# LoRA rows gathered by DMA, path weights turned on TensorE, six bias accumulations on GpSimd

**Profiler page.** One profiled execution on the slowest core, in us unless ns is written; L12 is line 12 of the kernel. 1 busy time (PEld: TensorE's weight loads), 2 busy tenths in 40 slices (PEclk: granted clock), 3 DMA queues, 4 the chain that ended last, 5 costly groups with the idle time before them and its releaser, 6 DMA issues.

```text
span 466.5 us, 6169 instructions
## 1 busy us (share of the span) xinstructions
PE 445.2 (95%) x1958; PEld 350.3 (75%) x1958; DVE 298.9 (64%) x393; ACT 252.5 (54%) x471; POOL 147.6 (32%) x301
## 2 busy tenths in 40 slices
PE   8999978999898999999999899999989999999992
PEld 7877756788777868777888677788777778878881
DVE  5794999968998385666155766505666741464454
ACT  6644645399875575444761644584164458324331
POOL 2002294021850002631006562101655110186424
PEclk9998989899999999999999999999999999999998
DMA  8480444525564210000003400000330000022002
GB/s 277 180 315 21 147 149 180 197 74 193 167 220 148 84 75 18 0 1 1 1 0 113 158 0 0 0 0 0 135 135 0 0 0 0 1 86 94 1 0 90
DMA packets 11702, 38.04 MB, mean 82 GB/s; under 512 B 1562, under 2 KB 1562, under 8 KB 10660
## 3 DMA queue, kind: packets, MB, share of 16 engines
q1 hardware_dynamic: 11252, 34.67, 21.1%
q10 hardware_dynamic: 432, 3.15, 1.9%
HBM read 33.61 MB, written 4.19 MB: 81 GB/s over the span
## 4 chain that ended last, share of the span: by engine, by line
issue 50%; POOL 19%; PE 17%; DVE 9%; ACT 4%; POOLq 1%; DVEq 0%; ACTq 0%
PE bank L1005 8%; PE bank L1018 6%; POOL root L426 4%; POOL raw L447 3%; DVE bias L787 2%; DVE z_l L781 2%; DVE h_l L781 2%; POOL raw L453 1%; POOL raw L406 1%; POOL var L424 1%; POOL work L411 1%; POOL var L429 1%; POOL corr L425 1%; PE bank L1181 1%; POOL var L428 1%
## 5 line engine op out<-in xcount | busy, mean ns | idle before, releaser
L1005 PE MATMUL bank<-stage_h,z_h 128*128 128x512 f32 x192 | 78.4, 408 | 0.0
L1005 PE MATMUL bank<-stage_h,z_l 128*128 128x512 f32 x192 | 75.5, 393 | 0.0
L1005 PE MATMUL bank<-stage_l,z_h 128*128 128x512 f32 x192 | 75.2, 392 | 0.0
L926 DVE SCALAR_TENSOR_TENSOR work<-bank,rstd,bias 128x512 f32<-128x512 f32 x48 | 36.0, 751 | 53.6 <-PE bank L1005 47.8
L424 POOL TENSOR_TENSOR var<-sumsq,eps_sum 128x2 f32<-128x2 f32 (+1 forms) x33 | 7.8, 237 | 194.8 <-ACT bank L673 194.8
L673 ACT ACTIVATE bank<-work 128x512 f32<-128x512 f32 x64 | 38.4, 599 | 56.4 <-DVE work L922 29.2
L664 ACT ACTIVATE z_h<-bank 128x512 fp32r<-128x512 f32 x48 | 28.6, 596 | 61.5 <-PE bank L1181 61.5
L1005 PE MATMUL bank<-x_h,mb_h 128*128 128x512 f32 x128 | 50.8, 397 | 0.0
L1005 PE MATMUL bank<-x_h,mb_l 128*128 128x512 f32 x128 | 49.9, 390 | 0.0
L1005 PE MATMUL bank<-x_l,mb_h 128*128 128x512 f32 x128 | 49.9, 389 | 0.0
L932 DVE TENSOR_TENSOR z_l<-bank,z_h 128x512 fp32r<-128x512 f32 x48 | 33.1, 691 | 21.5 <-ACT z_h L664 21.5
(11 more groups left out here) (179 smaller groups left out, 994.2 us busy)
## 6 DMA issues: line engine op xcount, KB each, us to landing
raw<-in_ent SPq DMA_DIRECT2D x24, 512.0 KB, 3.6
work<-in_ent SPq DMA_DIRECT2D x8, 512.0 KB, 3.7
raw<-in_xr SPq DMA_DIRECT2D x4, 1024.0 KB, 4.8
out<-raw SPq DMA_DIRECT2D x16, 256.0 KB, 2.4
raw<-in_path SPq DMA_DIRECT2D x6, 512.0 KB, 3.8
amp<-in_xt ACTq DMA_DIRECT2D x3, 1024.0 KB, 4.9
fold<-in_ap SPq DMA_DIRECT2D x8, 256.0 KB, 5.3
amp<-in_wc SPq DMA_DIRECT2D x4, 256.0 KB, 4.8
```

The lines of the kernel that those rows point to most:

```text
L926: nc.vector.scalar_tensor_tensor(work[:, i, :], bank[i][:, :], rstd[:, n - NT:n - NT + 1], bias[:, st, :], ALU.mult, ALU.add).then_inc(v_d ...
L1005: last = nc.tensor.matmul(dst, a, b, start=n == 0, stop=n == len(passes) - 1)
```

**Starting point.**

- median of 3 runs: 468.73 us (467.54 to 468.86)
- span of the profiled execution: 466.5 us
- PE busy: 445.2 us (95%)
- PE weight loads: 350.3 us (75%)
- DVE (VectorE) busy: 298.9 us (64%)
- ACT (ScalarE) busy: 252.5 us (54%)
- POOL (GpSimd) busy: 147.6 us (32%)
- DMA: 38.04 MB, mean 82 GB/s

**Computes.**

```python
H = einsum('btd,od->bto', x, W) + einsum('btr,bor->bto', einsum('btd,brd->btr', x, A[idx]), Bm[idx]) * s[idx]
amp = sigmoid(H @ amp_w + amp_b)
ph = tanh(H @ ph_w + ph_b) * pi
h = (cos(ph) + sin(ph)) * amp
for l in range(2):
    e = h @ ent_w[l] + ent_b[l]                      # 512 -> 2048
    h = layer_norm(h + e @ ent_pw[l] + ent_pb[l])    # 2048 -> 512, gain and shift ln3
    t = einsum('bsd,pdf->pbsf', h, path_w[l]) + path_b[l]
    mod = cos(phase[l]) + sin(phase[l])
    h = layer_norm(h + sum_p(t[p] * mod[p]))         # gain and shift ln4
return x + h
```

**Change tried.**

- The split tables of the adapters (q and a, high and low) are written to HBM; for each batch the rows of its adapter are copied by DMA into a compact block there, and loaded from it into the stacks. The selection matmuls and the copies go. The writes, the four index reads and the eight copies stand in SyncE's queue between the eighth and the ninth load of the folds; the stacks are now 128 rows high (48 used, the others zero).
- The path matrices come transposed from the host. ScalarE scales one of the pair by a column of mod, VectorE adds the other, scaled, GpSimd adds the identity, and TensorE transposes the tile (four 128 x 128) into a PSUM bank. All eight path tiles now stand in the second fold, four at its steps 1 to 4 and four at 11 to 14. mod is worked out by columns and no longer spread by matmuls.
- The gain of a stage is applied where it is read from PSUM, so that centring and the high part are one operation of ScalarE.
- Of the 16 bias accumulations of the first fold, six are done by GpSimd into an accumulator of its own, added to VectorE's at the end.
- LoRA products of the first batch stand at steps 5 to 12 of the first fold; its first four slices stand between steps of the second fold, no longer ahead of it.

```diff
-PATH_LOAD = ((6, 9, 11, 13), (3, 6, 8, 11))
+PATH_LOAD = ((1, 2, 3, 4), (11, 12, 13, 14))
...
+                if g == 2 * RING - 1:
+                    sp.wait_ge(q_lo, 2)
+                    sp.dma_start(q_pool[0], q_h.bitcast(F32)).then_inc(pooled, 16)
...
+                    sp.wait_ge(pooled, 64)
+                    for bb in range(B):
+                        v = sp.value_load(idx_i[0:1, bb:bb + 1], min_val=0, max_val=NADAPT - 1)
+                        for pool_rows, pick in ((q_pool, q_pick), (a_pool, a_pick)):
+                            sp.dma_start(pick[bb], pool_rows.rearrange("h (a r) c -> a h r c", a=NADAPT)[
+                                bass.ds(v, 1)].rearrange("o h r c -> (o h) r c")).then_inc(picked, 16)
+                    sp.wait_ge(const_done, 5)
+                    sp.wait_ge(picked, 2 * B * 16)
+                    load_stack(0)
...
-                    own.inc(nc.gpsimd.tensor_tensor(slot, slot, mod[:, :, :], ALU.mult), pool)
...
-                    own.inc(nc.gpsimd.tensor_tensor(tile[u % 2], slot[:, 0, :], slot[:, 1, :], ALU.add), pool)
...
+            for n, k in enumerate(POOL_ACC):          # (5, 7, 9, 11, 13, 15)
+                pool.wait_ge(raw_in[k % RING], raw_value(k))
+                own.inc(nc.gpsimd.tensor_scalar(part, raw_slot[k % RING][:, D:2 * D], col[:, ENT_B + k:ENT_B + k + 1],
+                                                None, ALU.mult), pool)
+                nc.gpsimd.tensor_tensor(total, total, part, ALU.add).then_inc(pool_acc, 1)
...
+            def path_scale(l, j):
...
+                nc.scalar.activation(first, first, ACT.Copy,
+                                     scale=trig_col[:, 0, 2 * l * KT + j:2 * l * KT + j + 1]).then_inc(path_scaled, 1)
...
+            def path_mix(l, j):
...
+                nc.vector.scalar_tensor_tensor(path_t[:, j, :], slot[:, D:2 * D], trig_col[:, 0, c:c + 1],
+                                               slot[:, 0:D], ALU.mult, ALU.add).then_inc(path_mixed, 1)
...
-            def select_a(bb, dst):
...
-                nc.tensor.matmul(dst[STACK[0], :], pick_a_high, am_h[:, :], start=True, stop=False)
-                nc.tensor.matmul(dst[STACK[0], :], pick_a_low, am_l[:, :], start=False,
-                                 stop=True).then_inc(a_mm, 1)
...
+            def path_turn(n):
+                st, k = (1, n) if n < KT else (3, n - KT)
...
+                for j in range(KT):
+                    last = nc.tensor.transpose(stage_bank(st, k)[:, j * P:(j + 1) * P],
+                                               path_t[:, j, k * P:(k + 1) * P], ident[:, :])
+                last.then_inc(path_mm, 1)
...
+            pe.wait_ge(lsum_done, ITEMS)
+            for k in range(FT):
+                ent_step(1, k)
+                if k in SLICE_STEP:                   # {1: 0, 4: 1, 7: 2, 10: 3}
+                    first_slice(SLICE_STEP[k])
+                if k in PATH_STEP:                    # {3: 0, 4: 1, 5: 2, 6: 3, 12: 4, 13: 5, 14: 6, 15: 7}
+                    path_turn(PATH_STEP[k])
+            first_slice(4)
+            spread_bias(0)
...
```

More of the change, by code:

```diff
@@ L51 @@
 SCALE = LN4_B + L * KT
-NCOLS = SCALE + 1
+PHASE = SCALE + 1
+PATH_B = PHASE + 2 * L * KT
+NCOLS = PATH_B + 2 * L * KT
 ROUND = 1.5 * 2 ** 23
@@ L80, in inc, with build @@
             engine.wait_ge(self.sem, self.loop + self.count)
-def build(nc, xt, xr, wc, ap, bt, aa, idx, cols, phase, pathb, entpb, gb_rows, ent, path, out):
+def build(nc, xt, xr, wc, ap, bt, aa, idx, cols, entpb, gb_rows, ent, path, out):
     ctx = ExitStack()
@@ L158, in build @@
         lsum_first = tile
[L159 to L163, removed]
+        late_h, late_l = stage_h[:, STAGES - 1, :, :], stage_l[:, STAGES - 1, :, :]
+        q_h = late_h[:, 0:2, :].rearrange("p a b -> p (a b)")
+        q_l = late_h[:, 2:4, :].rearrange("p a b -> p (a b)")
+        am_h, am_l = late_l[:, 0, :], late_l[:, 1, :]
+        a_pool = nc.dram_tensor("a_pool", (2, NADAPT * RANK, D), F32, kind="Internal").ap()
+        q_pool = nc.dram_tensor("q_pool", (2, NADAPT * RANK, 2 * D), F32, kind="Internal").ap()
+        a_pick = nc.dram_tensor("a_pick", (B, 2, RANK, D), F32, kind="Internal").ap()
+        q_pick = nc.dram_tensor("q_pick", (B, 2, RANK, 2 * D), F32, kind="Internal").ap()
         w_in = [sem(f"w_in{k}") for k in range(KT)]
@@ L185, in build @@
         trig = sem("trig")
-        rows_done = sem("rows_done")
+        path_b_done = sem("path_b_done")
+        path_b_set = sem("path_b_set")
+        pooled = sem("pooled")
+        picked = sem("picked")
+        stack_in = sem("stack_in")
+        path_scaled = sem("path_scaled")
+        path_mixed = sem("path_mixed")
+        path_ready = sem("path_ready")
+        path_mm = sem("path_mm")
         hi_done = sem("hi_done")
@@ L191, in build @@
         acc_done = sem("acc_done")
+        pool_acc = sem("pool_acc")
+        pool_joined = sem("pool_joined")
         b_hi = sem("b_hi")
@@ L247, in build, with acc_value @@
             for k in range(FT):
-                if k in PATH_LOAD[l]:
-                    STEPS.append(("P", l, PATH_LOAD[l].index(k)))
+                for h in range(L):
+                    if l == 1 and k in PATH_LOAD[h]:
+                        STEPS.append(("P", h, PATH_LOAD[h].index(k)))
                 STEPS.append(("E", l, k))
         at = {step: g for g, step in enumerate(STEPS)}
+        POOL_ACC = (5, 7, 9, 11, 13, 15)
+        def acc_value(e):
+            return e - sum(k < e for k in POOL_ACC)
         def raw_value(g):
@@ L287, in shift_col @@
             return col[:, base + k:base + k + 1]
-        PATH_U = [2 * l * KT for l in range(L)]
-        ENT_U = [(2 * l + 1) * KT for l in range(L)]
+        FIRST = {0: 0, 1: KT, 3: 2 * KT, 2: 3 * KT}
         LO_FOLD = 3 * KT
-        LORA_EARLY = {1: (1, 2), 2: (3, 4)}
-        LORA_LATE = {12: (5, 6), 13: (7, 8)}
-        X_FIRST = (8, 9, 10, 11)
+        ENT_BANK = (KT, 0)
+        LORA_STEP = {5: 1, 6: 2, 7: 3, 8: 4, 9: 5, 10: 6, 11: 7, 12: 8}
+        X_STEP = {13: 0, 14: 1, 15: 2, 16: 3}
+        SLICE_STEP = {1: 0, 4: 1, 7: 2, 10: 3}
+        TURN_STEP = {5: 0, 8: 1, 11: 2, 14: 3}
+        PATH_STEP = {3: 0, 4: 1, 5: 2, 6: 3, 12: 4, 13: 5, 14: 6, 15: 7}
         BIAS_ORDER = (0, 1, 3, 2)
@@ L301, in build, with stage_bank @@
         ITEMS = NSLICE
+        def stage_bank(st, k):
+            if st % 2:
+                return bank[6 + k % 2][:, :]
+            return bank[ENT_BANK[st // 2] + k][:, :]
         def order(with_next):
@@ L396, in _ @@
             nc.gpsimd.memset(root[:, :], 0.0).then_inc(v_done, NT)
+            pool.wait_ge(const_done, 1)
+            pool.wait_ge(path_b_done, 1)
             for l in range(L):
[L400 to L405, removed]
-                    own.inc(nc.gpsimd.tensor_tensor(slot, slot, mod[:, :, :], ALU.mult), pool)
[L407 to L410, removed]
-                    own.inc(nc.gpsimd.tensor_tensor(tile[u % 2], slot[:, 0, :], slot[:, 1, :], ALU.add), pool)
-                    diagonal = tile[u % 2][:, k * P:(k + 1) * P]
-                    nc.gpsimd.tensor_tensor(diagonal, diagonal, ident[:, :], ALU.add).then_inc(scaled, 1)
@@ L415, in _ @@
-            pool.wait_ge(acc_done, L * FT)
-            nc.gpsimd.memset(ones, 1.0).then_inc(ones_done, 1)
+                for m in range(KT):
+                    u = l * KT + m
+                    nc.gpsimd.tensor_scalar(bias[:, 2 * l + 1, m * P:(m + 1) * P], ident[:, :], path_c[:, u:u + 1],
+                                            None, ALU.mult).then_inc(path_b_set, 1)
+            part, total = path_t[:, 0, :], path_t[:, 1, :]
+            own.inc(nc.gpsimd.memset(total, 0.0), pool)
@@ new lines, in _ @@
+            for n, k in enumerate(POOL_ACC):
[3 more added lines that the diff above has]
+                nc.gpsimd.tensor_tensor(total, total, part, ALU.add).then_inc(pool_acc, 1)
+                pool.wait_ge(pool_acc, n + 1)
+            pool.wait_ge(acc_done, acc_value(FT))
+            nc.gpsimd.tensor_tensor(bias[:, 0, :], bias[:, 0, :], total, ALU.add).then_inc(pool_joined, 1)
@@ L420, in token_scale @@
+            for l in range(L):
+                for j in range(KT):
+                    pool.wait_ge(path_mixed, l * KT + j + 1)
+                    diagonal = path_t[:, j, j * P:(j + 1) * P]
+                    nc.gpsimd.tensor_tensor(diagonal, diagonal, ident[:, :], ALU.add).then_inc(path_ready, 1)
             def token_scale(b, st, i, tiles=2):
@@ L506, in stage_high, with stage_tile @@
                 act.wait_ge(mean_done, u + 1)
[L507 to L530, removed]
+                if (st, k) == (STAGES - 1, 0):
+                    act.wait_ge(pooled, 64)
+                nc.scalar.activation(stage_h[:, st, k, :], tile[u % 2], ACT.Identity,
+                                     bias=mean).then_inc(stage_hi, 1)
+            def stage_tile(st, k):
+                stage_sum(st, k)
+                stage_high(st, k)
```

(218 more changed lines are left out.)

293 lines of the change are left out of this document (121 added, 172 removed).

**Predicted.** The prediction took TensorE to bound the kernel, less tightly in the folds. Its terms, 11 + 0 + 4, some 15 us off 468.7, gave about 453.5 us, with a range of 445 to 464.

**Outcome.** The edit cost 0.58% of the run time.

The changed kernel takes 471.54 us (median; 470.94 to 471.87), the kernel before 468.71: a ratio of 1.0058, 95% interval 1.0038 to 1.0078. It is slower by 2.8 us, 0.6%: small, but clear of the noise. The profiled executions' spans are 469.1 and 466.5 us.

The account below looks back on a forecast made before the run.

Parts of the forecast that it names:

- 11 us in the first fold: First fold, 61 us before: expected at 50 us, as work leaves VectorE and TensorE there, 11 us won.
- nothing in the second fold with its tail: Second fold and tail: interleaving's gains taken back by eight path tiles, 32 transposes and eight more ring loads, so 0.
- 4 us in the loop: Batch loop: six selection matmuls leave each of three batches, 18 times 0.226 us on TensorE, 4 us won.
- 45 us of matmuls at the loop's pace: First fold: 16 steps are 192 matmuls and eight for LoRA, 45 us at the batch loop's pace.
- the stretching of VectorE beside GpSimd: First fold: GpSimd's two 512-wide operations for each of six accumulations, 20 us, under which VectorE still stretches.
- the strongest way to the other side: Both folds: gather holds the loads' queue, starving TensorE; 10 us lost in each, about 485 us; slower had chance 0.07.
- GpSimd's six accumulations: First fold: six of sixteen accumulations leave VectorE for GpSimd, part of the 11 us won there.

**Why the prediction was wrong.**

The forecast was about 453.5 us (its terms add up to 453.7), some 15 us faster, by three terms: 11 us in the first fold, nothing in the second fold with its tail, 4 us in the loop. The measured time is 471.54 us, 2.8 slower than 468.71. The main cause is the gather of the LoRA rows: with its wait alone taken out of SyncE's queue (the first stack filled from SBUF, the copies moved behind the last load) the kernel took 455.47 us (ratio to before 0.9697, where the change as made has 1.0058), which is 16.9 us of the 18.0 between forecast and measurement. That without it the time is so near the forecast is luck: the second fold with its tail then lost 12.0 us that were put at nothing, the loop won 7.9 more than forecast, and the two in large part cancel. By the spans of the profiled executions:

| stretch | before | after | forecast of the gain | gain |
|---|---|---|---|---|
| to the first fold | 35.3 us | 33.5 | - | 1.8 |
| first fold | 60.8 | 65.7 | 11 | -4.9 |
| second fold and tail (up to the loop) | 75.0 | 86.4 | 0 | -11.4 |
| batch loop | 295.4 | 283.5 | 4 | 11.9 |

**The first fold was to take 50 us.** It took 65.7. The estimate counted 45 us of matmuls at the loop's pace and 5 for the stretching of VectorE beside GpSimd, and nothing for the gather. The first two came out in sum: with the gather's wait taken away the fold takes 49.2 us. Not as reasoned, though: each of GpSimd's five adds stretched the operation of VectorE that began beside it (by 0.3 to 1.0 us, as 1.78 in place of 0.74), beside its scalings they kept their length, and TensorE waited only 1.9 us in that fold. The step that failed is the term that was put at nothing, the gather. I named it as the strongest way to the other side, that the gather's round trips hold the queue of the folds' loads, but kept it out of the likeliest case and gave all of "slower" 0.07. But the diff shows a chain of dependent transfers on a queue that runs in order: write the tables, wait, read four indices and issue eight copies, wait, load. The queue stood so from about 35 to 61 us, and the loads it held are consumed at one each 2.7 us from a ring of four. TensorE stood 12.1 us, waiting for the first batch's stack of LoRA rows at the end of that chain, and then ran at half clock for 4 us (starts 0.43 us apart, 0.23 in the loop). With the same gather put in pieces between the loads, the first batch's rows first, the kernel took 457.32 us. The page of before had a row for the length of a transfer (3.6 us for a load), so three in a row could be summed; the index reads and the issue of the copies, 11 us, and the landing of the last, 8 us, could not.

**The second fold and the tail were to come out even.** They lost 11.4 us (87.0 us long also without the gather's wait, so this is a loss of its own). Three parts of it are seen. Turning a tile, its four transposes, costs TensorE 0.43 us, by the starts of two steps with a turn between them, the step itself 2.75 (start, duration), 3.5 us for eight:

```profile
126.80 2.75 PE bank L1036 x12
129.98 2.75 PE bank L1036 x12
```

TensorE waits 5.4 us for the first stage tile, the part of the first folded matrix that the first batch's first slice reads, since the first slice now stands behind the fold's second step, while seven loads have to land before the tile is made; with that slice two steps later the kernel took 468.30 us, about 3 us less, and 3.4 us came back as other waits. The tail, from the first batch's fifth slice to the loop, is 19.9 us where it was 15.2. Between 160 and 180 us ScalarE is busy for 18.40 us there, where before it was 13.85 (before, then changed; the fourth busy time is ScalarE's):

```profile
160.00:180.00 20.00, 19.32 (x80) 14.31 (x79) 14.01 (x27) 13.85 (x32) 1.24 (x4) 1.00 0.14 54
160.00:180.00 20.00, 18.93 (x86) 14.38 (x84) 11.83 (x19) 18.40 (x40) 0.00 (x0) 1.00 0.04 5
```

That ScalarE sets the tail is not shown: with the last path tiles two steps earlier it was 16.8, but the kernel won only 1.4 us of 471.5, which is not clear of the noise. How the rest divides is open.

**The loop was to win 4 us, by the 18 selection matmuls.** It won 11.9, and this is why the loss is only 2.8 us. The selection part was about right in size: with LoRA products of 48 rows as before, what remains, of which no run takes the selection products out alone, is 1.63 us from one iteration to the next, and 2.7 us over the whole loop, whose start stands behind a wait of 3.8 us and runs at a lower clock (0.91 of full speed between 180 and 200 us). The part that was missed is the shape of the LoRA product. With the stacks filled to 128 rows with zeros it costs TensorE 0.4 us less than with 48, eight times an iteration; with 48 rows alone put back in the loop the kernel took 481.78 us, 10.1 us more, 9.2 of them in the loop by the spans. I read the change to 128 rows as one that changes nothing, since a product of 48 rows and one of 128 stream the same 512 columns.

**GpSimd's six accumulations** were counted as part of the first fold's gain. With VectorE doing all 16 again the kernel took 473.26 us, some 2 us more, which is not clear of the noise, so while the gather's wait stood they were not where the time went either way.

**What to carry to other kernels.**

A chain of dependent transfers does not belong in the queue that feeds a ring of loads: price its legs before anything else, with a run where no trace has rows for them, and put it between the loads in pieces, the piece needed first ahead of the others. Compare the starts of matmuls around one of another shape: a stack of 48 rows filled with zeros to 128 was worth more here than all that the loop won beside it, the selection products taken away included. When a change lowers every engine's busy time, look for the window in which no engine and no DMA is busy.

**What the runs showed of the hardware.**

A matmul whose weights fill 48 of the array's rows, between matmuls of 128, costs 0.4 us more than one of 128 rows (1.30 against 0.90 us from the transposes before it to the second product behind it), in both the step in and the step out. The Trainium skill, TensorEngine Tiling (Array Packing), Key Properties, says that changing the tiling mode drains TensorE; the trace agrees, with that 0.4 us, if a product of 48 rows counts as another mode, which no run here shows by itself. Weights are loaded ahead elsewhere (with 128 rows from 0.24 us before their matmul); those of a 48-row product, and of the one behind it, began to load only when their own matmul did. For fewer columns no such cost shows: the selection products, 128 rows by 48 columns, step in at 0.35 and 0.31 us and out at 0.23, as 128 x 128 products do in the changed kernel (0.35, 0.32, 0.23).

A copy of 64 KB from HBM to HBM, last of eight, landed 8.08 us after its issue, where a load of 512 KB into SBUF takes 3.4 us (median of the changed kernel); each index read with two copies held the issuing queue for 2.7 to 2.9 us (first copies issued at 41.44, 44.36, 47.10 and 49.83 us).

GpSimd's adds stretched VectorE's operations and its scalings by a column did not: in the first fold without the gather's wait, VectorE's splits of 1.23 us took 1.56 to 1.65 where they began beside an add, and its operations of 0.68 us took 0.68 beside a scaling (at 59.38 and 59.98 us).
